# Softmax sums of two-layer cross attention: two 56-column products with half a tile of ones in place of one 112-column product, and a division on 56 columns

**Trace summary.** How to read it: one execution, slowest core, us unless ns; L and a number is a source line. 1 busy time by engine, 2 the same in 40 slices (tenths; PEclk the granted TensorE clock), 3 DMA queues, 4 the chain that set the end, 5 groups by cost and what they waited for, 6 DMA issues and landing times.

```text
span 1484.6 us, 42586 instructions
## 1 busy us (share of the span) xinstructions
PE 1418.8 (96%) x18048; PEld 1132.1 (76%) x18048; DVE 880.3 (59%) x2292; ACT 588.2 (40%) x1194; POOL 678.1 (46%) x662
## 2 busy tenths in 40 slices
PE   5998999999999999999999999999999999999897
PEld 3777777877887778877888778887788777887775
DVE  5156536686366654667546773567636676457673
ACT  2234423453344433445234443344434443344343
POOL 0325224662356533564345633466334563256575
PEclk9999999999999999999999999999999999999999
DMA  9654432344514553236623466133441445221420
GB/s 348 212 191 174 173 126 84 122 157 149 182 64 150 172 196 126 84 131 216 215 79 115 136 202 237 57 123 128 168 151 64 147 140 197 77 64 58 138 67 28
DMA packets 117289, 209.66 MB, mean 141 GB/s; under 512 B 9724, under 2 KB 90492, under 8 KB 116508
## 3 DMA queue, kind: packets, MB, share of 16 engines
q1 hardware_dynamic: 116988, 206.60, 40.5%
q10 hardware_dynamic: 112, 0.34, 0.1%
HBM read 153.96 MB, written 76.57 MB: 155 GB/s over the span
## 4 chain that ended last, share of the span: by engine, by line
PE 81%; DVE 10%; DMA 4%; issue 3%; ACT 1%; POOL 0%; POOLq 0%; SPq 0%; ACTq 0%; DVEq 0%
PE sc_ps L747 19%; PE job_ps L670 18%; PE job_ps L683 17%; PE pv_ps L768 10%; PE max_ps L707 9%; DVE max_ps L989 5%; PE job_ps L783 4%; PE job_ps L795 2%; PE job_ps L813 2%; DVE recip L1010 2%; DMA max_keys<-mask_rows 1%; DVE xt_lo L976 1%; DMA wk_lo<-weights 1%; DVE chunk_max L989 1%; DMA weights<-in_Wk0T_dram 1%
## 5 line engine op out<-in xcount | busy, mean ns | idle before, releaser
L989 DVE CUSTOM_DVE_ANT_0 max_ps<-max_ps,bias_row 112x500 f32<-112x500 f32 x768 | 507.3, 701 | 302.1 <-PE max_ps L707 301.4
L1212 POOL TENSOR_TENSOR acc<-acc,probs 125x448 f32<-125x448 f32 x384 | 444.9, 1181 | 225.8 <-ACT probs L948 225.8
L948 ACT ACTIVATE probs<-sc_ps 125x448 f32<-125x448 f32 x768 | 380.6, 542 | 412.4 <-PE sc_ps L747 276.8
L1212 POOL TENSOR_TENSOR acc<-probs 125x448 f32<-125x448 f32 x128 | 144.7, 1151 | 374.0 <-ACT probs L948 374.0
L747 PE MATMUL sc_ps<-max_rows,max_keys 64*125 64x224 f32 x1536 | 226.8, 270 | 12.1 <-DVE max_rows L1001 9.4
L768 PE MATMUL pv_ps<-probs,vals 125*32 125x112 f32 x6144 | 206.0, 265 | 0.6 <-ACT probs L948 0.5
L747 PEld LDWEIGHTS sc_ps<-max_rows,max_keys 64*125 64x125 f32 x1536 | 171.3, 186 | 17.8 <-DVE max_rows L1001 10.2
L683 PE MATMUL job_ps<-wv_hi,xt_hi 128*125 128x512 f32 x384 | 159.0, 414 | 9.8 <-ACT vals L900 7.6
L768 PEld LDWEIGHTS pv_ps<-probs,vals 125*32 125x32 f32 x6144 | 139.4, 110 | 32.3 <-issue 1.0
L670 PE MATMUL job_ps<-xt_hi,wk_hi 128*128 128x500 f32 x384 | 156.8, 408 | 3.1 <-DVE xt_lo L976 3.1
L683 PE MATMUL job_ps<-wv_lo,xt_hi 128*125 128x512 f32 x384 | 152.1, 396 | 0.0
(11 more groups left out here) (92 smaller groups left out, 2271.4 us busy)
## 6 DMA issues: line engine op xcount, KB each, us to landing
vals<-in_ctx_dram SPq DMA_DIRECT2D x32, 750.0 KB
context_turned<-in_ctxT_dram SPq DMA_DIRECT2D x7, 3000.0 KB, 18.5
mem_hi<-context_hi SPq DMA_DIRECT2D x28, 750.0 KB, 6.8
xt_lo<-context_turned SPq DMA_DIRECT2D x21, 1000.0 KB, 5.2
context_hi<-xt_hi SPq DMA_DIRECT2D x21, 1000.0 KB, 4.6
context_lo<-xt_lo SPq DMA_DIRECT2D x21, 1000.0 KB, 7.5
mem_lo<-context_lo SPq DMA_DIRECT2D x27, 750.0 KB, 4.4
wo<-in_Wo0T_dram SPq DMA_DIRECT2D x8, 1024.0 KB, 9.7
```

What stands on the lines that cost most here:

```text
L948: nc.scalar.activation(tile_of(n).rearrange("p j c -> p (j c)"), sc_ps[n % SC][0:TP, 0:W], ACT.Exp).then_inc(s_exp, 1)
L989: nc.vector.tensor_tensor_reduce(out=bank, in0=bank, in1=bias_row[:, layer, c * CW:(c + 1) * CW], scale=1.0, scalar=FLOOR, op0=ALU.add, op ...
L1212: nc.gpsimd.tensor_tensor(acc[0:TP, h, :], first, probs[0:TP, n % RING * W:(n % RING + 1) * W], ALU.add).then_inc(s_acc, 1)
```

**Old kernel.**

| | before |
|---|---|
| median of 3 runs | 1489.04 us (1487.1 to 1490.89) |
| the profiled execution | 1486.52 us, span 1484.6 us, granted clock 0.99 |
| PE busy | 1418.8 us (96%), 18048 matmuls |
| VectorE busy | 880.3 us (59%) |
| ScalarE busy | 588.2 us (40%) |
| GpSimd busy | 678.1 us (46%) |
| chain that ended last, by engine | PE 81%, DVE 10%, DMA 4%, issue 3%, ACT 1% |

**Computes.**

```python
# layer 0 (layer 1: layer norm first, keys and values are the memory itself, no output bias)
Q = (x @ Wq.T + bq).reshape(B, L, 32, 16)
K = (ctx @ Wk.T + bk).reshape(B, Vn, 32, 16)
V = (ctx @ Wv.T + bv).reshape(B, Vn, 32, 16)
scores = where(mask, einsum('blhd,bvhd->bhlv', Q, K) / 4, -inf)
attn = softmax(scores)
out = einsum('bhlv,bvhd->blhd', attn, V).reshape(B, L, 512) @ Wo.T + bo
x = layernorm(x + out) * ln_g + ln_b
```

**Patch.** The tile of ones becomes two tiles, of which the first has ones in its left 16 columns and the second in its right 16, zeros elsewhere. Each product with 112 columns becomes two with 56 that add into the same 56 columns: the rows of a head then hold that head's sum alone. The numerators' halves go to an SBUF tile `numer` in place of the PSUM bank, and ScalarE's copy no longer waits for the sums. The division takes the reciprocal of 56 columns, adds the halves, multiplies, and in layer 0 adds the bias.

```diff
-        recip = sb("recip", [P, PW])
+        recip = sb("recip", [P, S])
         half0 = sb("half0", [P, S])
+        numer = sb("numer", [P, 2, S])
...
-                        for p in range(PAIRS):
-                            h, q = divmod(p, PR)
-                            mm = pe.matmul(bank[CG * p:CG * p + CG, 0:PW], vals[0:TP, ONES, :], x[h][:, jj, q * PW:(q + 1) * PW],
-                                           start=n == 0 and jj == 0, stop=n == TAIL and jj == GJ - 1, skip_group_check=True, tile_position=(0, CG * p))
+                        for head in range(2):
+                            for p in range(PAIRS):
+                                h, q = divmod(p, PR)
+                                c = q * PW + head * S
+                                mm = pe.matmul(bank[CG * p:CG * p + CG, 0:S], vals[0:TP, ONES + head, :], x[h][:, jj, c:c + S],
+                                               start=n == 0 and jj == 0 and head == 0, stop=n == TAIL and jj == GJ - 1 and head == 1,
+                                               skip_group_check=True, tile_position=(0, CG * p))
                 mm.then_inc(s_job, 1)
...
                 act.wait_ge(s_pv, (u + 1) * G)
-                act.wait_ge(s_job, banks.done(key))
+                if u:
+                    act.wait_ge(s_free_dve, banks.freed(("sum", u - 1)))
                 for n in range(2):
                     t = slice(n * S, (n + 1) * S)
-                    nc.scalar.activation(job_ps[banks.slot(key)][:, NUMER][:, t], pv_ps[:, t], ACT.Identity, scale=hsel[:, n:n + 1]).then_inc(s_numer, 1)
+                    nc.scalar.activation(numer[:, n, :], pv_ps[:, t], ACT.Identity, scale=hsel[:, n:n + 1]).then_inc(s_numer, 1)
...
+                dve.wait_ge(s_job, banks.done(("sum", u)))
                 dve.wait_ge(s_numer, 2 * u + 2)
                 dve.wait_ge(s_free_dve, banks.freed(("sum", u)) - 1)
                 step.inc(nc.vector.reciprocal(recip[:, :], bank[:, SUMS]))
+                step.inc(nc.vector.tensor_tensor(half0[:, :], numer[:, 0, :], numer[:, 1, :], ALU.add))
                 step.wait()
-                step.inc(nc.vector.tensor_tensor(bank[:, RATIO], bank[:, NUMER], recip[:, :], ALU.mult))
-                step.wait()
-
-                ratio = bank[:, RATIO]
-                step.inc(nc.vector.tensor_scalar(half0[:, :], ratio[:, 0:S], cols[:, 2, ct:ct + 1] if layer == 0 else 0.0, None, ALU.add))
-                step.wait()
-                nc.vector.tensor_tensor(attn_of(layer, b)[:, ct, :], ratio[:, S:2 * S], half0[:, :], ALU.add).then_inc(s_free_dve, 1)
+                if layer:
+                    nc.vector.tensor_tensor(attn_of(layer, b)[:, ct, :], half0[:, :], recip[:, :], ALU.mult).then_inc(s_free_dve, 1)
+                else:
+                    step.inc(nc.vector.tensor_tensor(half0[:, :], half0[:, :], recip[:, :], ALU.mult))
+                    step.wait()
+                    nc.vector.tensor_scalar(attn_of(layer, b)[:, ct, :], half0[:, :], cols[:, 2, ct:ct + 1], None, ALU.add).then_inc(s_free_dve, 1)
...
+            nc.vector.memset(vals[:, ONES:ONES + 2, :], 0.0).then_inc(s_set, 1)
+            dve.wait_ge(s_set, 4)
+            for head in range(2):
+                nc.vector.memset(vals[:, ONES + head, head * HD:(head + 1) * HD], 1.0).then_inc(s_fill, 1)
```

More of the change, by code:

```diff
@@ L230, in sem @@
             return stack.enter_context(nc.semaphore(name))
-        vals = sb("vals", [P, J * VB + 2 * J * VU + 1, 32])
+        vals = sb("vals", [P, J * VB + 2 * J * VU + 2, 32])
         LAYER1 = J * VB
@@ L360, in cross_attention @@
         CONSTS = 8 * 16
-        FILLS = 2 + 2 + 2 * PAIRS + 2
+        FILLS = 2 + 3 + 2 * PAIRS + 2
         PIECES = NC * KT
@@ L395, in cross_attention @@
         piece = lambda n: (n % KT, slice(n // KT * CW, (n // KT + 1) * CW))
-        SUMS, NUMER, RATIO = (slice(n * PW, (n + 1) * PW) for n in range(3))
+        SUMS = slice(0, S)
         def load_masks(eng, layer, b):
@@ L1033, in queries0 @@
                 nc.vector.tensor_tensor(q_lo[0][:, :, :], q_lo[0][:, :, :], q_hi[0][:, :, :].bitcast(F32), ALU.subtract).then_inc(s_q0, 1)
-            nc.vector.memset(vals[:, ONES, :], 1.0).then_inc(s_fill, 1)
             nc.vector.memset(minus_half[:, :], -0.5).then_inc(s_fill, 1)
@@ L1039, in _ @@
             nc.vector.memset(pair_of[:, :], 0.0).then_inc(s_set, 1)
-            dve.wait_ge(s_set, 3)
+            nc.vector.memset(vals[:, ONES:ONES + 2, :], 0.0).then_inc(s_set, 1)
+            dve.wait_ge(s_set, 4)
+            for head in range(2):
+                nc.vector.memset(vals[:, ONES + head, head * HD:(head + 1) * HD], 1.0).then_inc(s_fill, 1)
             for layer in range(2):
```

**Outcome.** The edit cost 5.0% of the run time.

The kernel after takes 1560.76 us as the median of 4 runs (1559.97 to 1567.27), beside 1488.07 us (1486.06 to 1490.89) for the kernel before. The ratio is 1.0497, 95% interval 1.0463 to 1.053: slower by 5%, 73 us.

What follows compares the result with a forecast made beforehand. The prediction took TensorE's work in order to bound the kernel: 1489 us plus 12 for the split sums less 20 of waits behind divisions, 1481 us. It predicted 1482 us, with a range of 1464 to 1511 us.

Steps and rivals of the forecast that it cites:

- The sums on TensorE: In each unit's sums: 32 instructions become 64 with half the columns, 0.2 us more, 12 us in 64 units.
- an estimate of 15 ns each: In the sums on TensorE: a fixed cost of 15 ns for each instruction, so a unit's 64 take 0.96 us.
- the strongest way to a slower kernel: In TensorE's sums: instructions keep 24 ns whatever their columns, adding 49 us; the division gives back 17; time 1521 us.
- The division on VectorE: On VectorE: shorter reciprocal and product, one dependent step less in layer 1; from 1.74 to 0.9 to 1.1 us, 0.7 less.
- off the path and bringing nothing: On GpSimd, and likewise ScalarE's earlier copy: off the path, so no time gained or lost.
- What TensorE gets back: In TensorE's 48 us of waits for VectorE's reductions: 20 us stand right behind a division and are taken off.
- the sum of the prediction, 1481 us: Whole kernel: 1489 us plus 12 for the sums less 20 for TensorE's waits gives 1481 us.

**Why the prediction was wrong.**

The main cause of the measured outcome: the division's operations on SBUF tiles wait for GpSimd's running adds, TensorE waits for VectorE, which is late by that, and its clock falls behind the longer waits. With one PSUM operand in each of these operations, and the short sums kept, the kernel took 1481.29 us, beside 1487.55 us for the kernel before on the same chip; the changed kernel took 1560.76 us beside 1488.07. A unit is one of 64 pieces of the work, each with one set of sums and one division; the reductions are VectorE's maxima over `max_ps`, which TensorE must wait for before its next round of maxima.

**The sums on TensorE.** The prediction put 12 us on twice as many instructions with half the columns, by an estimate of 15 ns each, and saw in a fixed 24 ns each the strongest way to a slower kernel. They take 12 ns each, 0.79 us a unit in place of 0.77, which is 1.3 us for 64 units, so the way to a slower kernel that was named did not happen. The size of the term was near all the same, by another mechanism: with the products split and nothing else changed, the kernel took 1500.13 us beside 1490.42, 10 us more, and the matmuls' waits put down to issue rose from 1.5 to 7.7 us, in a few single waits away from the sums (9.4 us in the changed kernel). That the term came out near 12 us is luck: the fixed cost of 15 ns that it was worked out from isn't there. Why the added instructions bring such waits is open.

**The division on VectorE.** This is the step that failed and turned the sign. The prediction had the division fall by 0.7 us, to 0.9 to 1.1 us, pricing the new operations by their columns, and it put GpSimd down as off the path and bringing nothing. The arithmetic does that: with an operand of each in PSUM the mean division was 1.03 us, and 0.97 us in the changed kernel with GpSimd's adds cut to 8 columns. But while GpSimd adds 448 columns, which it does in its turn right behind a unit's first exponentials, an operation of 0.15 to 0.25 us takes up to 1.08 us, about the length of one add, and ends within 0.1 us behind an add's end; the operation that depends on it then meets the next add. In 50 of 64 units two operations waited so, in eight units three. The mean division went from 1.70 to 2.65 us, in those eight units to 3.6 us. The kernel before had an operand in PSUM in each of these operations, and its three took 0.22 to 0.28 us beside the same running adds. With the numerators moved to SBUF and the old sums kept, the kernel took 1596.3 us. The Trainium skill, "SBUF — State Buffer", section "SBUF: two separate sides", says that VectorE and GpSimd share a pair of ports as an exclusive lock: a VectorE operation in a 2-port mode, or one with two SBUF inputs beside a GpSimd operation that reads SBUF, waits for the whole of a GpSimd operation that started first, and the other way round. The traces agree for VectorE's wait, with 1.05 us against 0.15 us for one and the same addition; no GpSimd add that waited for VectorE stands out in them. The TENSOR_SCALAR has a single SBUF tile and took 1.02 against 0.25 us, which fits the 2-port case; no run shows which mode it had.

**What TensorE gets back.** The prediction gave 20 us of TensorE's 48 us of waits for the reductions to the division. The 48 were 35.7 us of weight loads and 12.2 us of matmuls; the matmuls' waits fell within those of the weight loads, so the sum counts them twice. The term came out about right: with the short sums the kernel stands at 1.007 of the kernel before with the old division and at 0.996 with the short division out of PSUM, and 1.1% are 16 us, give or take about 5 by the two intervals. The matmuls' waits for the reductions that went with it were 9.9 us; the rest of the 16 isn't accounted for. So the sum of the prediction, 1481 us, is near what the change costs without the waits for GpSimd, and the kernel with one PSUM operand in each operation took 1481.29 us. That the two agree within 1 us is partly luck, as the 12 us stood on a cost that isn't there and the 20 on waits counted twice.

**The clock, which the prediction left out.** Of the 74.6 us between the two spans, 43.0 are idle time of PE; 25.1 of these are its waits for reductions, 37.3 less 12.2, and 7.9 those put down to issue, 9.4 less 1.5. The other 31.6 are nearly all the same work at a lower clock (with the same 20096 matmuls and one PSUM operand in each operation of the division, PE was busy for 1418.6 us, beside 1418.8 before): behind a wait of 2.27 us the granted clock was 0.55 for 7.5 us, where waits of 0.37 and 0.15 us had left it at 1.00, and the mean over the span fell from 0.99 to 0.969. A mean lower by 0.021 over 1559 us is 65 us more at half speed, which lose half of that, 33 us. When the kernel before was given the same delays by added reciprocals of PSUM, the clock fell to 0.974 and the time rose to 1554.91 us. So the lateness of VectorE is enough for a loss of this size, 67 us with no product split. The split products, 10 us by themselves, come on top of the delay in the changed kernel; the delays were matched only roughly, so the two don't have to add up to its 73 us.

Not every long wait was followed by a low clock. In the changed kernel TensorE waited eight times for 2.25 to 2.27 us, and the mean granted clock of the 8 us behind was 0.57 to 0.79 each time; of twelve waits of 1.20 to 1.22 us, eight were followed by 0.79 and four by 1.00, among them the one behind the division of 476.70 us. The last 10 us of PE's added idle time are smaller waits: those for the mask rows rose from 2.6 to 6.8 us, for `xt_lo` from 4.2 to 6.9 and for `probs` from 1.4 to 3.8. What brings these is open.

**What to carry to other kernels.**

Before an operand of a short VectorE operation moves from PSUM to SBUF, look in the timeline at what GpSimd runs beside the operation: if it is an instruction on SBUF, price a short VectorE operation on SBUF tiles by the length of GpSimd's instruction, and a chain of dependent ones by as many of them. One operand left in PSUM took the whole wait away here. Waits of TensorE's matmuls and of its weight loads are not added up. A delay that TensorE has to wait out for some 2 us is to be priced with the slower clock behind it, which here cost about as much again (31.6 us of longer busy time beside 25.1 us of added waits). And splitting products is not free because their columns are: count the instructions added, and look at the waits put down to issue.

**What the runs showed of the hardware.**

- Products of 32 output rows and 56 columns, fp32, in four column groups side by side, run at 12 ns each (64 in 0.79 us); with 112 columns at 24 ns (32 in 0.77 us). Twice as many weight loads cost nothing that shows in the sums themselves.
- 2048 more matmuls and as many weight loads bring single waits of TensorE put down to issue, most of 0.5 to 3 us, 7.7 to 18.4 us in all, where there were 1.5 us.
- An addition of 56 columns out of two SBUF tiles takes 0.15 us with GpSimd idle, and 1.05 us beside adds of 448 columns on GpSimd; with one operand in PSUM it takes 0.20 us beside the same adds.
- Each operation of 56 columns that waited ended within 0.1 us behind the end of an add, and GpSimd's adds, queued one behind the other, took no longer for it (a mean of 1172 and 1151 ns, before 1181 and 1151).
- An operation with a single SBUF tile, TENSOR_SCALAR, waited too: 1.02 us against 0.25 us, and 0.28 us out of PSUM beside the same adds.
- A TensorE wait of 2.25 to 2.27 us was followed by a mean granted clock of 0.57 to 0.79 over 8 us in eight cases of eight, one of 1.20 to 1.22 us in eight cases of twelve, and one of up to 0.38 us behind a division in none, in the kernel before.
- A reciprocal out of PSUM takes 0.50 us on 56 columns and 0.85 us on 112: the half is not had at half the price.
